# Two-layer graph network on one core: step bases loaded without a run-time bounds check, and layer 0's one-hot made from offsets of ScalarE

**Profiler page.** One profiled execution on the slowest core, in us unless ns is written; L12 is line 12 of the kernel. 1 busy time (PEld: TensorE's weight loads), 2 busy tenths in 40 slices (PEclk: granted clock), 3 DMA queues, 4 the chain that ended last, 5 costly groups with the idle time before them and its releaser, 6 DMA issues. The chain is left out here.

```text
span 4708.4 us, 122772 instructions
## 1 busy us (share of the span) xinstructions
PE 3463.0 (74%) x30053; PEld 2898.7 (62%) x30053; DVE 3569.0 (76%) x15234; ACT 805.3 (17%) x1961; POOL 3171.9 (67%) x3260
## 2 busy tenths in 40 slices
PE   0188888888426777777730599999999978888862
PEld 0166666666425666666620488899889967767652
DVE  4588888888428999999982588888888856666642
ACT  0033333333300000000000122222222211111110
POOL 0177777775177777777767677777777368777772
PEclk9999999998657777776655699889898899999975
DMA  2344444443236777777723544444444168888875
GB/s 106 107 139 138 138 139 138 138 139 110 72 91 184 209 210 209 210 208 210 209 86 110 154 107 107 107 107 104 109 105 107 58 213 277 280 280 282 279 222 144
DMA packets 514147, 746.53 MB, mean 159 GB/s; under 512 B 101045, under 2 KB 363306, under 8 KB 512848
## 3 DMA queue, kind: packets, MB, share of 16 engines
q1 hardware_dynamic: 278476, 396.39, 26.3%
q0 software_dynamic: 86048, 182.32, 17.4%
q10 hardware_dynamic: 149494, 166.69, 11.5%
HBM read 567.52 MB, written 177.38 MB: 158 GB/s over the span
## 5 line engine op out<-in xcount | busy, mean ns | idle before, releaser
L1014 POOL DMA_INDIRECT gath<-z_table,src_g x2225 | 2254.4, 1013 | 709.1 <-issue 667.2
L1096 PE MATMUL ps_q<-q_part,low_hot 128*128 128x98 bf16 x9375 | 724.4, 249 | 288.2 <-DVE low_hot L1128 275.5
L1096 PEld LDWEIGHTS ps_q<-q_part,low_hot 128*128 128x128 bf16 x9375 | 609.0, 121 | 403.7 <-DVE low_hot L1128 403.7
L1136 DVE SCALAR_TENSOR_TENSOR picked<-high_row,high_e,ps_q 128x98 bf16<-128x98 f32 x3125 | 787.9, 311 | 24.4 <-PE ps_q L1096 1.3
L1507 PE MATMUL ps_a<-high_hot,low_hot 128*128 128x98 f32 x4096 | 721.1, 331 | 31.9 <-DVE high_hot L1550 16.6
L612 POOL TENSOR_TENSOR product<-edge_f,v_edge 128x320 f32<-128x320 f32 x630 | 601.1, 973 | 207.5 <-DVE r_e L725 207.1
L1507 PEld LDWEIGHTS ps_a<-high_hot,low_hot 128*128 128x128 f32 x4096 | 634.1, 228 | 118.8 <-issue 45.4
L1550 DVE TENSOR_SCALAR high_hot<-count_row,digit_c,alpha_c 128x98 f32<-128x98 f32 x2048 | 696.4, 340 | 0.7 <-issue 0.6
L1746 PE MATMUL ps_w<-rows,hot 128*64 128x128 f32 x4500 | 586.0, 281 | 129.5 <-DVE hot L1771 67.8
L1549 DVE TENSOR_SCALAR low_hot<-count_row,digit_c 128x128 f32<-128x128 f32 x2048 | 578.7, 283 | 120.0 <-PE ps_a L1507 58.6
L687 PEld LDWEIGHTS ps_s<-hot,hid 128*65 128x65 f32 x6300 | 447.7, 139 | 347.7 <-ACT hid L625 273.7
(11 more groups left out here) (309 smaller groups left out, 2452.1 us busy)
## 6 DMA issues: line engine op xcount, KB each, us to landing
rows<-stage SPq DMA_DIRECT2D x456, 320.0 KB, 3.9
edge_f<-in_ea ACTq DMA_DIRECT2D x636, 160.0 KB, 2.3
low_b<-lo_tab SPq DMA_DIRECT2D x625, 160.0 KB
stage<-gath SPq DMA_DIRECT2D x193, 320.0 KB
stage<-gath ACTq DMA_DIRECT2D x148, 320.0 KB
gath<-z_table,src_g POOLq DMA_INDIRECT x2225
stage<-gath POOLq DMA_DIRECT2D x104, 320.0 KB, 4.6
ea<-in_ea SPq DMA_DIRECT2D x636, 40.0 KB, 2.1
```

Source lines behind the costliest of these rows:

```text
L1014: pool.indirect_dma_start(rows[:, j, :], None, z_table, bass.IndirectOffsetOnAxis(ap=src_g[:, t:t + 1], axis=0)).then_inc(rows_in, 16)
L1096: ins = pe.matmul(ps_q[u][:, j * HI:(j + 1) * HI], low_hot[:, u, j * P:(j + 1) * P], q_part[:, k, :], start=(k == 0), stop=(k == 2))
L1136: ins = v.scalar_tensor_tensor(out=picked[:, u, j, :], in0=high_row[:, :], scalar=high_e[:, bass.ds(t, 1)], in1=ps_q[u][:, j * HI:(j + 1) ...
```

**Starting point.**

| | value |
|---|---|
| time, median of 3 runs (range) | 4713.17 us (4698.64 to 4713.92) |
| profiled execution: own time, span | 4710.01 us, 4708.4 us |
| VectorE busy in the span | 3569.0 us (76%) |
| TensorE matmul busy in the span | 3463.0 us (74%) |
| GpSimd busy in the span | 3171.9 us (67%) |
| ScalarE busy in the span | 805.3 us (17%) |
| first and last one-hot of layer 0 start at | 209.2 us, 1156.5 us |
| first and last one-hot of the last loop start at | 3795.4 us, 4607.1 us |

**Task.**

```python
def layer0(h, dst, edge_attr_16):                 # edge messages from 16 edge features
    e = silu(edge_attr_16 @ W_emb + b_emb) @ W_lin + b_lin
    return h + segment_sum(e, dst)

def layer1(h, src, dst, edge_attr_64):            # attention over the edges
    z, ze = h @ Wn.T, edge_attr_64 @ We.T
    e = leaky_relu(z[src] @ a_src + z[dst] @ a_dst + ze @ a_e, 0.2)
    alpha = softmax of e over the edges of each dst
    return segment_sum(alpha[:, None] * z[src], dst)

h = relu(layernorm(x)); x = x + layer0(h, dst, edge_attr_16)
h = relu(layernorm(x)); x = x + layer1(h, src, dst, edge_attr_64)
```

**Change tried.**

`base_at` loads the base into a register as before, but states its bounds to the compiler and asks for no check of them at run time. In layer 0, ScalarE computes `offs = dst - base` (128x5) six steps ahead with an activation, and VectorE's one-hot compares the columns with those offsets, in a tensor_tensor of two operands in place of the scalar_tensor_tensor that added and compared; the one-hot has fixed addresses and a wait on the offsets. The one-hot of the last loop is left as it is.

```diff
--- before.py
+++ after.py
@@ -503,7 +503,8 @@
             return eng.value_load(counts[0:1, 4:5], min_val=1, max_val=most_x)
 
         def base_at(eng, g):
-            return eng.value_load(base_row[0:1, bass.ds(g, 1)], min_val=0, max_val=n_nodes - 1)
+            return nc.s_assert_within(eng.value_load(base_row[0:1, bass.ds(g, 1)]), 0, n_nodes - 1,
+                                      skip_runtime_bounds_check_because="the row holds nodes")
 
         def entry_at(eng, s, least=0):
             return eng.value_load(step_gb[0:1, bass.ds(s, 1)], min_val=least * 2 ** NODE_BITS,
@@ -542,6 +543,7 @@
                 ea = tensor(c, "ea", [P, RING, P])
                 edge_f = tensor(c, "edge_f", [P, RING, TILES, K64])
                 product = tensor(c, "product", [P, HALF, TILES, K64])
+                offs = tensor(c, "offs", [P, RING, TILES])
                 cols = tensor(c, "cols", [P, TILES, W])
                 hot = tensor(c, "hot", [P, RING, TILES, W])
                 hid = tensor(c, "hid", [P, 2, TILES, H + 1])
@@ -552,7 +554,7 @@
                 const0, zeroed = sem(c, "const0"), sem(c, "zeroed")
                 embedded, activated, summed, added = (
                     sem(c, n) for n in ("embedded", "activated", "summed", "added"))
-                hot_set = sem(c, "hot_set")
+                offset_set, hot_set = sem(c, "offset_set"), sem(c, "hot_set")
                 product_set, r_set = sem(c, "product_set"), sem(c, "r_set")
                 ea_zero = sem(c, "ea_zero")
                 h0_set, h0_added = sem(c, "h0_set"), sem(c, "h0_added")
@@ -625,6 +627,11 @@
                         act.activation(hid[:, u % 2, :, 0:H], ps_u[u % 2][:, 0:TILES * H].rearrange("p (j h) -> p j h", j=TILES),
                                        ACT.Silu).then_inc(activated, 1)
 
+                    def offset(u, g, col):
+
+                        act.activation(offs[:, u, :], dst_e[:, bass.ds(g * TILES, TILES)], ACT.Identity,
+                                       bias=neg_base[:, bass.ds(col, 1)]).then_inc(offset_set, 1)
+
                     def next_h0(r):
 
                         act.wait_ge(h0_added, r + 1)
@@ -635,6 +642,8 @@
                     for u in range(RING):
                         load_features(act, u, u)
                     act.wait_ge(const0, 3)
+                    for u in range(RING):
+                        offset(u, u, u)
                     act.activation(h0[:, :], xn[:, 0, :], ACT.Relu, bias=shift0[:, 0:1], scale=rstd0[:, 0:1]).then_inc(h0_set, 1)
                     silu(0, 0)
                     with act.Fori(0, M // RING - 1) as i:
@@ -643,6 +652,9 @@
 
                             act.wait_ge(summed, s + 1)
                             silu(s + 1, u + 1)
+                            act.wait_ge(hot_set, s + 1)
+                            alone(act)
+                            offset(u, i * RING + (u + RING), i * RING + (u + RING))
                             act.wait_ge(product_set, s + 1)
                             alone(act)
                             load_features(act, i * RING + (u + RING), u)
@@ -652,8 +664,11 @@
 
                         act.wait_ge(summed, s + 1)
                         silu(s + 1, u + 1)
+                        g = group_of(act, entry_at(act, u))
+                        act.wait_ge(hot_set, s + 1)
+                        offset(u, g, n_groups + u)
                         act.wait_ge(product_set, s + 1)
-                        load_features(act, group_of(act, entry_at(act, u)), u)
+                        load_features(act, g, u)
                     next_h0(M // RING - 1)
                     with act.Fori(0, x) as i:
                         for u in range(RING):
@@ -661,9 +676,13 @@
 
                             act.wait_ge(summed, s + 1)
                             silu(s + 1, u + 1)
+                            g = group_of(act, entry_at(act, i * RING + (u + RING)))
+                            act.wait_ge(hot_set, s + 1)
+                            alone(act)
+                            offset(u, g, i * RING + (n_groups + u + RING))
                             act.wait_ge(product_set, s + 1)
                             alone(act)
-                            load_features(act, group_of(act, entry_at(act, i * RING + (u + RING))), u)
+                            load_features(act, g, u)
                         next_h0(i + M // RING)
 
                 @block.tensor
@@ -707,11 +726,11 @@
                     v.wait_ge(const0, 3)
                     x = extra_rounds(v)
 
-                    def one_hot(u, g, col):
-
-                        v.scalar_tensor_tensor(out=hot[:, u], in0=dst_e[:, bass.ds(g * TILES, TILES)].unsqueeze(2).to_broadcast([P, TILES, W]),
-                                               scalar=neg_base[:, bass.ds(col, 1)], in1=cols[:, :, :], op0=ALU.add,
-                                               op1=ALU.is_equal).then_inc(hot_set, 1)
+                    def one_hot(s, u):
+
+                        v.wait_ge(offset_set, s + 1)
+                        v.tensor_tensor(hot[:, u], cols[:, :, :], offs[:, u, :].unsqueeze(2).to_broadcast([P, TILES, W]),
+                                        ALU.is_equal).then_inc(hot_set, 1)
 
                     def finish(s, u, g, b):
 
@@ -726,28 +745,24 @@
                                         ALU.add).then_inc(r_set, 1)
 
                     for u in range(HALF):
-                        one_hot(u, u, u)
+                        one_hot(u, u)
                     v.memset(acc[:, 0:n_pad // 2], 0.0).then_inc(zeroed, 1)
                     v.wait_ge(zeroed, 2)
                     with v.Fori(0, M // RING - 1) as i:
                         for u in range(RING):
                             s = i * RING + u
                             b = base_at(v, s)
-                            one_hot((u + HALF) % RING, i * RING + (u + HALF), i * RING + (u + HALF))
+                            one_hot(s + HALF, (u + HALF) % RING)
                             finish(s, u, s, b)
                     for u in range(RING):
                         s = M - RING + u
                         b = base_at(v, s)
-                        if u < HALF:
-                            one_hot(u + HALF, s + HALF, s + HALF)
-                        else:
-                            one_hot(u - HALF, group_of(v, entry_at(v, u - HALF)), n_groups + u - HALF)
+                        one_hot(s + HALF, (u + HALF) % RING)
                         finish(s, u, s, b)
                     with v.Fori(0, x) as i:
                         for u in range(RING):
-                            one_hot((u + HALF) % RING, group_of(v, entry_at(v, i * RING + (u + HALF))),
-                                    i * RING + (n_groups + u + HALF))
                             entry = entry_at(v, i * RING + u)
+                            one_hot(i * RING + (M + u + HALF), (u + HALF) % RING)
                             finish(i * RING + (M + u), u, group_of(v, entry), base_of(v, entry))
```

**Estimate beforehand.** VectorE's data operations were taken to bound layer 0, GpSimd the end of the last loop. One-hot 37 us plus check 40 us made 77, cut to 50 for holds: 4713 - 50 = 4663 us, 4610 to 4712 eight times in ten.

**Outcome.** The edit saved 3.7% of the run time.

The changed kernel takes 4541.18 us (median of 4 runs, 4521.45 to 4547.99) against 4713.55 us before: 0.963 of it, 95% interval 0.9601 to 0.966. That is 172 us, more than three times the 50 us forecast.

What follows compares the result with a forecast made beforehand.

Steps and rivals of the forecast that it cites:

- the check: Layer 0: dropping the base load's register operations trims an estimated third of VectorE's 0.19 us issue idle a step, 40 us.
- the claim on the last loop: Last loop: GpSimd's gathers until 4578 us and scatters until 4660 us set the end; a quicker VectorE buys nothing.
- VectorE's three data operations: Layer 0, 300 to 900 us: they add up to 597 of 600 us, so VectorE sets the pace.
- The one-hot's form: Layer 0: a tensor_tensor at 493 ns against 552 ns saves 59 ns over 631 steps, 37 us.
- The address arithmetic of the old one-hot: Layer 0: it gives way to one wait on ScalarE, counted as neutral.
- Being held off oftener: Layer 0: GpSimd's multiply holds off the tensor_tensor too, oftener in shorter steps; 50 us of the 77 survive.
- The slower side: Layer 0: ScalarE's extra work delays PE, then VectorE, 0.15 us in 631 steps; about 4758 us; slower by over 0.3%: 0.12.

**Why the prediction was wrong.**

The forecast was 4663 us, a gain of 50 us, in a range from 4610 to 4712 us; the kernel took 4541 us. The direction and one of the named parts, the check, were right; the size of that part failed, and so did the claim on the last loop.

**The main cause.** VectorE's instruction sequencer (its queue), which loads the base, checks it, computes addresses and waits, set the pace of layer 0's loop before, and not VectorE's data path. The check's two instructions are recorded at 190 and 23 ns; with the gaps around them 0.28 us pass in the trace from the start of the first to the start of the next address work (601.63 to 601.91 us). 624 base loads of layer 0 at 0.28 us are 175 us. With the check alone taken away, layer 0 shrank from 947.3 to 775.5 us, 171.8 us, and the kernel took 4523 us: the whole gain and a little more than the complete change at 4541 us.

**The step that failed: reading the issue idle as the price of the queue.** The forecast took VectorE's three data operations for the limit and priced the check at a third of the 0.19 us of issue idle (idle with no wait in the profile) that VectorE showed before a one-hot, 40 us in all; it was worth about 172 us. That idle is only the part of the queue's time that no data work happened to cover. VectorE's busy time looked full (597 of 600 us) because one-hots stood at a mean of 796 ns, held off while GpSimd multiplied, and those holds covered queue time. When GpSimd's multiply was cut to a fifth in the kernel before, the one-hot fell to 551 ns, the idle before it rose from 76 to 149 us in 600, and the step stayed at 1.47 us (1.48 before; layer 0 took 938.1 in place of 947.3 us): the holds had cost next to nothing, and the queue set the step. When one more 0.31 us load of the base was added to the kernel without the check, layer 0 grew by 0.348 us for each. The busy sum was a queue-bound loop in disguise; what would have shown it is the sum of the queue's own records in a step with their gaps, which the run with the short multiply lays bare at 1.36 us for a plain step. The trace of the kernel before had it too: from the base load at 602.94 us to the next at 604.32 us pass 1.39 us, filled with the queue's own records and the gaps between them.

**The one-hot's form (37 us forecast).** Its median of 552 ns against 493 ns for a tensor_tensor was read correctly, but VectorE's data path was not the limit. With the check put back, the offsets and the tensor_tensor alone saved 38 us (4675 us; in the profiled execution 53.5 us in layer 0, less 10.5 us in the last loop and 5.5 us elsewhere), close to the 37 us forecast for 59 ns a one-hot; that is no confirmation, for in 300 to 900 us VectorE also waited 61 us in 427 steps for ScalarE's offsets, and the issue idle before the one-hot was nearly gone. The address arithmetic of the old one-hot (a fused operation of 80 to 105 ns a step) had been called neutral and was queue time as well; how the gain divides between the two wasn't tried. On top of the missing check neither is worth anything: with the old form of the instruction on ScalarE's offsets the kernel took 4519 us, and without offsets 4523 us.

**Being held off oftener.** The forecast cut its gain from 77 to 50 us because in shorter steps GpSimd would hold off the one-hot oftener. Oftener was right, and costly was not: the median rose from 552 to 618 ns, though the same tensor_tensor takes 493 ns in the last loop, but 42% of the one-hots lasted over 800 ns before and 4% after (300 to 900 us). So the mean fell, from 796 to 589 ns, while GpSimd's multiply rose from a mean of 973 to 1074 ns. The timelines show how. Before, a one-hot that the queue delivers late starts while a multiply runs and lasts 1.26 us (start, duration us, instruction, idle before):

```profile
601.31 1.68 POOL L612 TENSOR_TENSOR product<-edge_f,v_edge 128x320 f32<-128x320 f32 x2
...
602.07 1.26 DVE L712 SCALAR_TENSOR_TENSOR hot<-dst_e,neg_base,cols 128x320 f32<-128x320 f32 x1 [0.51 <-issue]
...
603.25 0.21 DVE L720 TENSOR_TENSOR acc<-acc,ps_s 65x64 f32 x1
603.39 0.47 DVE L725 TENSOR_REDUCE r_e<-product 128x320 f32 x1
```

With the check alone taken away it follows the reduction at once, and both engines keep to about 1.07 us a step:

```profile
599.46 4.32 POOL L613 TENSOR_TENSOR product<-edge_f,v_edge 128x320 f32<-128x320 f32 x4
...
600.29 0.62 DVE L713 SCALAR_TENSOR_TENSOR hot<-dst_e,neg_base,cols 128x320 f32<-128x320 f32 x1
...
600.84 0.21 DVE L721 TENSOR_TENSOR acc<-acc,ps_s 65x64 f32 x1
...
600.97 0.47 DVE L726 TENSOR_REDUCE r_e<-product 128x320 f32 x1
...
601.36 0.62 DVE L713 SCALAR_TENSOR_TENSOR hot<-dst_e,neg_base,cols 128x320 f32<-128x320 f32 x1
...
601.91 0.21 DVE L721 TENSOR_TENSOR acc<-acc,ps_s 65x64 f32 x1
602.04 0.47 DVE L726 TENSOR_REDUCE r_e<-product 128x320 f32 x1
...
602.43 0.62 DVE L713 SCALAR_TENSOR_TENSOR hot<-dst_e,neg_base,cols 128x320 f32<-128x320 f32 x1
```

The Trainium skill's page "SBUF — State Buffer" (Who interferes with whom) says that a VectorE instruction with two SBUF inputs contends with a GpSimd instruction that reads SBUF, while one with at most one such input, outside the 2-port perf modes, does not. The traces agree: the one-hot, with two, reaches 1273 ns before and is back at a mean of 551 ns with the short multiply; the reduction, with one, took 467 to 487 ns before from 300 to 900 us, and 467 to 475 ns with the check alone away, where GpSimd's multiplies follow each other without idle.

**What stopped the gain.** With the check away GpSimd's multiply, its addition and its wait for the block that it adds (ScalarE's `h`) fill the whole of the window from 300 to 900 us, with the change as with the check alone away (604 us by its rows in both), at 1.20 to 1.26 us a step. That GpSimd is the limit of layer 0 now is read from this and not shown: VectorE's holds lengthen its multiplies, VectorE's queue still leaves 43 us of issue idle in the changed kernel (28.9 us before the one-hot, 14.2 us before the reduction), and no run cut GpSimd's work with the check away.

**The last loop.** The forecast said that a quicker VectorE buys nothing there because the end belongs to GpSimd's gathers and scatters. The end does belong to them, but their pace is not independent of VectorE: 520 gathers went from 1050 to 1005 ns, 23 us. With the check put back in the last loop alone they took 1074 ns and the kernel 4580 us, 39 us more than the full change. So the check there costs time; by what path is open. The traces narrow it: 127 of the 520 gathers took 1200 ns or more before, 37 after, and before the change VectorE's one-hot instructions ran during 70% of the time of such a gather (868 of 1240 ns on the mean), and during 50% of the time of those under 960 ns (476 of 944 ns). That fits gathers held off by those instructions, more of them long beside the loop with the check; no run isolated it.

**The slower side.** The forecast's way to be slower was that ScalarE's extra activation and waits reach TensorE by way of the silu, and VectorE through TensorE. VectorE's addition, which waits for TensorE, had 0.0 us of idle before it from 300 to 900 us, in the changed kernel and with the check put back. What did show, with the check present, was a direct wait of VectorE for the offsets, 61 us, and it cost less than the offsets saved; in the changed kernel VectorE waited 4 us for offsets in the whole of layer 0.

**What to carry to other kernels.**

In a loop with addresses loaded at run time, add up the sequencer's own records (loads, register operations, asserts, waits, with the gaps between them) for one step and compare the sum with the step; if it comes close, expect to pay for every instruction there at about its length, however busy the data path looks. Idle marked "issue" can be far below that cost, since a data instruction that another engine holds off hides the rest: here a third of that idle, 0.06 us a step, was taken for the price of the check, and the check was worth 0.275 us of each 1.48 us step. Look then for checks of bounds that the data already guarantee. The way to test the reading is to shorten the hold or to add one more load, and see which of the two moves the time.

**What the runs showed of the hardware.**

A run-time bounds check on one loaded value took VectorE's sequencer 190 + 23 ns in records and about 0.28 us with gaps; a load of one value from SBUF into a register took 305 ns there and 0.348 us of the step. The Trainium skill's page "Perfetto Trace Analysis" (Per-engine timelines) has the sequencer decode an instruction, push it into the wait queue and go on to the next one while the engine works. The traces agree in that the base load runs while the reduction does (in the kernel before a load of 0.32 us starts at 604.32 us and a reduction of 0.47 us at 604.37 us), and they add that the sequencer can nevertheless be the slower of the two: 1.47 us a step against 551 + 477 + 210 ns of data work with the multiply cut short.

GpSimd's gathers in the last loop, 520 with the same bytes, had means of 1005 to 1010 ns in the four kernels without the check in that loop, and 1050 to 1074 ns in the four with it; 37 to 47 of them reached 1200 ns without it, and 127 to 169 with it.
